# The first expert's second matrix rounded memory to memory, and the last row tile normed in halves

**Trace summary.** The page is one execution under the profiler, slowest core; times in us unless marked ns, Lnnn a source line. Parts: engine busy times, 40 slices in busy tenths (PEclk is TensorE's granted clock), DMA queues, the critical chain, the costliest instruction groups (busy, mean ns, idle before and its releaser), DMA issues.

```text
span 1090.2 us, 21113 instructions; the slowest of 8 cores (1081.2 to 1090.2 us)
## 1 busy us (share of the span) xinstructions
PE 978.6 (90%) x6505; PEld 521.5 (48%) x6505; DVE 508.1 (47%) x1233; ACT 520.7 (48%) x875; POOL 311.0 (29%) x429
## 2 busy tenths in 40 slices
PE   3999999999999999989825989999999999999990
PEld 1455565656655555545413444444444444444440
DVE  3566677677777767677653542121212020102452
ACT  2566676767776767678815413121222222131352
POOL 1123434444544442222101032131303130321144
PEclk9999999999999999999955999999999999999995
DMA  9995899979999998437799969999898989894993
GB/s 250 169 95 60 101 127 105 120 83 93 117 114 115 103 109 96 146 112 237 257 293 271 221 129 212 192 231 182 205 199 195 210 177 224 177 269 108 293 370 156
DMA packets 41691, 188.66 MB, mean 173 GB/s; under 512 B 5359, under 2 KB 5359, under 8 KB 32240
## 3 DMA queue, kind: packets, MB, share of 16 engines
q0 software_dynamic: 24880, 105.68, 63.5%
q1 hardware_dynamic: 16704, 81.62, 23.2%
HBM read 223.73 MB, written 71.30 MB: 271 GB/s over the span
## 4 chain that ended last, share of the span: by engine, by line
PE 77%; issue 6%; DVE 5%; DMA 5%; ACT 3%; POOL 2%; SPq 1%; DVEq 0%; another core or an unknown queue 0%; POOLq 0%; ACTq 0%
PE ps L1511 18%; PE ps L1537 16%; PE ps L524 14%; PE ps L569 5%; PE ps L1034 4%; PE ps L601 3%; PE ps L794 2%; PE ps L804 2%; DMA AR<-accd 2%; PE ps L898 1%; PE ps L945 1%; PE ps L1444 1%; DMA AR<-hsT 1%; DMA AR<-x1s,idxc 1%; PE ps L952 1%
## 5 line engine op out<-in xcount | busy, mean ns | idle before, releaser
L1511 PE MATMUL ps<-AR 128*128 128x512 bf16 x1024 | 228.6, 382 | 2.6 <-ACT AR L1622 2.6
L1537 PE MATMUL ps<-AR 128*128 128x512 bf16 x992 | 220.7, 379 | 2.2 <-ACT AR L1648 1.9
L524 PE MATMUL ps<-AR 128*128 128x512 bf16 x768 | 182.1, 380 | 0.1
L1648 ACT ACTIVATE AR<-ps 128x512 bf16<-128x512 f32 x128 | 75.5, 597 | 158.1 <-PE ps L1511 158.1
L1511 PEld LDWEIGHTS ps<-AR 128*128 128x128 bf16 x1024 | 94.1, 98 | 113.4 <-issue 6.6
L1537 PEld LDWEIGHTS ps<-AR 128*128 128x128 bf16 x992 | 94.1, 98 | 109.9 <-issue 2.8
L1622 ACT ACTIVATE AR<-ps 128x1024 bf16<-128x1024 bf16 x32 | 32.4, 1024 | 167.9 <-PE ps L1444 164.7
L524 PEld LDWEIGHTS ps<-AR 128*128 128x128 bf16 x768 | 71.6, 98 | 72.8 <-issue 2.5
L1575 DVE TENSOR_SCALAR AR<-ps,gcol 128x512 f32<-128x512 f32 x48 | 33.8, 746 | 135.7 <-PE ps L1537 127.5
L1692 POOL DMA_INDIRECT accd<-AR,idxc x24 | 38.2, 1590 | 148.8 <-DVE AR L1575 97.8
L558 DVE CAST AR<-ps 128x512 bf16<-128x512 f32 x96 | 65.8, 685 | 30.5 <-PE ps L524 30.4
(11 more groups left out here) (201 smaller groups left out, 1526.7 us busy)
## 6 DMA issues: line engine op xcount, KB each, us to landing
w<-w POOLq DMA_DIRECT2D x64, 512.0 KB, 15.5
AR<-w SPq DMA_DIRECT2D x32, 1024.0 KB, 12.6
AR<-w POOLq DMA_DIRECT2D x28, 1024.0 KB, 21.2
AR<-hs SPq DMA_DIRECT2D x16, 512.0 KB, 6.3
accd<-AR SPq DMA_DIRECT2D x16, 512.0 KB, 3.9
AR<-w SPq DMA_DIRECT2D x4, 2048.0 KB, 20.8
AR<-accd SPq DMA_DIRECT2D x16, 512.0 KB, 10.6
x1s<-AR SPq DMA_DIRECT2D x16, 256.0 KB, 2.8
```

Of the source, the lines that this page charges most:

```text
L524: mm = T.matmul(ps[:, 0:512], w[:, kk, 128 * (i % 2):128 * (i % 2 + 1)], g.hs_fm[b][:, 512 * kk:512 * (kk + 1)], start=(kk == 0), stop=(kk ...
L1511: mm = T.matmul(ps[:, 0:512], w1[:, kk, 128 * (m % 4):128 * (m % 4 + 1)], xe[:, KTOP * kk:KTOP * (kk + 1)], start=(kk == 0), stop=(kk == 7))
L1537: mm = T.matmul(pss[nh][:, 0:512], g.h_fm[kk][:, 128 * tm:128 * (tm + 1)], w2[:, kk % 4, 512 * nh:512 * (nh + 1)], start=(kk == 0), stop=( ...
L1648: A.activation(out=g.h_fm[m], in_=g.PS[(24 * e + m) % 6][:, 0:512], func=AF.Silu).then_inc(g.a_f1.sem, g.a_f1.up(e, m))
```

**Timings so far.**

| what | value |
|---|---|
| median of 3 runs | 1090.3 us (1089.15 to 1091.65) |
| profiled execution, its time | 1091.73 us |
| its span on the slowest core | 1090.2 us (cores: 1081.2 to 1090.2) |
| TensorE busy | 978.6 us (90%) |
| ScalarE busy | 520.7 us (48%) |
| VectorE busy | 508.1 us (47%) |
| GpSimd busy | 311.0 us (29%) |
| TensorE busy, 540 to 560 us | 3.88 of 20 us, granted clock 0.57 |
| TensorE busy, 560 to 580 us | 6.11 of 20 us, granted clock 0.50 |
| TensorE busy, 580 to 620 us | 32.49 of 40 us, granted clock 0.78 |
| share of transfers, 390 to 430 us | 1.02 |
| share of transfers, 430 to 470 us | 0.35 |

**Computes.**

```python
# x: [2048, 1024] per core, E = 8 experts, k = 512 rows per expert
o = delta_rule_and_ema(silu(conv(x @ Wq.T)), ..., x)        # 4 heads of 256, chunks along the rows
x1 = layernorm(x + rmsnorm(o) @ Wo.T)
probs = softmax(x1 @ choice_w.T)                             # [2048, 8]
G, I = top_k(probs.T, 512)                                   # each expert picks its rows
h = silu(x1[I] @ w1[e])                                      # 512x1024 @ 1024x2048
y = h @ w2[e]                                                # 512x2048 @ 2048x1024
out = layernorm(x1 + scatter_add(I, G * y))
```

**Modification.** The second matrix of expert 0 joins the memory-to-memory chunks, which become 72: units 2 to 5 issue five instead of four, and unit 14, which had none, issues four. The matrix is then loaded as bfloat16 in four pieces of 1 MB at the place of the float32 pieces; ScalarE's four roundings and their staging are gone. Of the last row tile, the statistics, the norm to bfloat16, the transposes, their evacuation and the logit matmuls go in two halves of 512 columns; its float32 norm comes after the evacuations of the transposes, and the evacuation of tile 14 comes ahead of the norm of tile 15.

```diff
 
 S, D, H, DK = 2048, 1024, 4, 256
 NCH, NT, E, KTOP, FF = 16, 16, 8, 512, 2048
-NPC = 64
+NPC = 72
 ADDED = 6
 PLAIN = 8
 EPS_L2, EPS_RMS, EPS_LN = 1e-6, 1e-5, 1e-5
...
 
     s = []
     for t in range(lo, hi):
-        s += [x for x in (("W", t, 0), ("N", t - 1), ("W", t, 1), ("X", t - 2), ("L", t - 3)) if 0 <= x[1] < NT]
+        turn = (("W", t, 0), ("N", t - 1), ("W", t, 1), ("X", t - 2), ("L", t - 3))
+        if t == NT:
+            turn = (("X", t - 2), ("N", t - 1), ("L", t - 3))
+        s += [x for x in turn if 0 <= x[1] < NT]
     return [(lo_slot(lo) + (i + 0.5) / len(s), x) for i, x in enumerate(s)]
 
 
...
     V.wait_ge(g.pe_wo.sem, g.pe_wo.at(t, nh))
     V.tensor_tensor(out=r[:, 512 * nh:512 * (nh + 1)], in0=r[:, 512 * nh:512 * (nh + 1)],
                     in1=g.PS[g.rot.place["W", t, nh]][:, 0:512], op=ALU.add).then_inc(g.v_res.sem, g.v_res.up(t, nh))
-    if nh == 1:
+    if t == NT - 1:
+        mv, st = g.lnmv[t % 4], g.lnst[t % 4]
+        V.wait_ge(g.v_res.sem, g.v_res.at(t, nh))
+        V.bn_stats(out=st[:, 6 * nh:6 * (nh + 1)], in_=r[:, 512 * nh:512 * (nh + 1)]).then_inc(
+            g.v_bn.sem, g.v_bn.up("x1", t, nh))
+        if nh == 1:
+            V.wait_ge(g.v_bn.sem, g.v_bn.at("x1", t, 1))
+            V.bn_aggr(out=mv[:, 0:2], in_=st[:, 0:12]).then_inc(g.v_mv.sem, g.v_mv.up("x1", t))
+    elif nh == 1:
         V.wait_ge(g.v_res.sem, g.v_res.at(t, 1))
         dve_norm(g, V, "x1", t, r, g.lnmv[t % 4])
 
...
 
 
 def pe_X(g, T, t):
-    n = g.rot.take(T, ("X", t), g.a_xf, t)
-    T.wait_ge(g.a_x1b.sem, g.a_x1b.at(t))
+    n = g.rot.take(T, ("X", t), g.a_xf, *((t, 0) if t == NT - 1 else (t,)))
+    T.wait_ge(g.a_x1b.sem, g.a_x1b.at(t, 0) if t == NT - 1 else g.a_x1b.at(t))
     for f in range(8):
+        if t == NT - 1 and f == 4:
+            mm.then_inc(g.pe_xp.sem, g.pe_xp.up(t, 0))
+            n = g.rot.take(T, ("X", t, 1), g.a_xf, t)
+            T.wait_ge(g.a_x1b.sem, g.a_x1b.at(t))
         mm = T.transpose(g.PSb[n][:, 128 * f:128 * (f + 1)], g.x1b[t % 4][:, 128 * f:128 * (f + 1)], g.c_identb[:, :])
     mm.then_inc(g.pe_xp.sem, g.pe_xp.up(t))
 
...
         d = g.d_x1b[t % 4]
         A.wait_ge(d.sem, d.at(t - 4))
         A.wait_ge(g.pe_xp.sem, g.pe_xp.at(t - 4))
+    if t == NT - 1:
+        for i in range(2):
+            A.activation(out=g.x1b[t % 4][:, 512 * i:512 * (i + 1)], in_=g.res[t % 6][:, 512 * i:512 * (i + 1)],
+                         func=AF.Identity, scale=mv[:, 3:4], bias=mv[:, 4:5]).then_inc(
+                             g.a_x1b.sem, g.a_x1b.up(t) if i == 1 else g.a_x1b.up(t, 0))
+        return
     A.activation(out=g.x1b[t % 4], in_=g.res[t % 6], func=AF.Identity, scale=mv[:, 3:4],
                  bias=mv[:, 4:5]).then_inc(g.a_x1b.sem, g.a_x1b.up(t))
+    act_x1f(g, A, t)
+
+
+def act_x1f(g, A, t):
+
+    mv = g.lnmv[t % 4]
     A.wait_ge(g.a_x1b.sem, g.a_x1b.at(t))
     A.activation(out=g.res[t % 6], in_=g.res[t % 6], func=AF.Identity, scale=mv[:, 3:4],
                  bias=mv[:, 4:5]).then_inc(g.a_x1f.sem, g.a_x1f.up(t))
 
 
 def act_X(g, A, t):
-    A.wait_ge(g.pe_xp.sem, g.pe_xp.at(t))
+    A.wait_ge(g.pe_xp.sem, g.pe_xp.at(t, 0) if t == NT - 1 else g.pe_xp.at(t))
     if t >= 2:
         A.wait_ge(g.pe_lg.sem, g.pe_lg.at(t - 2))
+    if t == NT - 1:
+        for i in range(2):
+            if i == 1:
+                A.wait_ge(g.pe_xp.sem, g.pe_xp.at(t))
+            A.activation(out=g.x1fm[t % 2][:, 512 * i:512 * (i + 1)],
+                         in_=g.PSb[g.rot.place[("X", t, 1) if i == 1 else ("X", t)]][:, 512 * i:512 * (i + 1)],
+                         func=AF.Copy).then_inc(
+                             g.a_xf.sem, g.a_xf.up(t) if i == 1 else g.a_xf.up(t, 0))
+        act_x1f(g, A, t)
+        return
     A.activation(out=g.x1fm[t % 2], in_=g.PSb[g.rot.place["X", t]][:, 0:1024],
                  func=AF.Copy).then_inc(g.a_xf.sem, g.a_xf.up(t))
 
...
 def pe_L(g, T, t):
     cw = g.cws.rearrange("p (kk m) -> p kk m", kk=8)
     ps = g.PS[g.rot.take(T, ("L", t), g.v_lg, t)]
-    T.wait_ge(g.a_xf.sem, g.a_xf.at(t))
+    T.wait_ge(g.a_xf.sem, g.a_xf.at(t, 0) if t == NT - 1 else g.a_xf.at(t))
     for f in range(8):
+        if t == NT - 1 and f == 4:
+            T.wait_ge(g.a_xf.sem, g.a_xf.at(t))
         mm = T.matmul(ps[:, 0:8], g.x1fm[t % 2][:, 128 * f:128 * (f + 1)], cw[:, f, :], start=(f == 0), stop=(f == 7))
     mm.then_inc(g.pe_lg.sem, g.pe_lg.up(t))
 
...
                 Q = 4 * e + kk // 4
                 if tm == 0:
                     T.wait_ge(g.a_f1.sem, g.a_f1.at(e, kk))
-                    if kk % 4 == 0 and e == 0:
-                        T.wait_ge(g.a_e0.sem, g.a_e0.at(Q))
-                    elif kk % 4 == 0:
+                    if kk % 4 == 0:
                         T.wait_ge(g.d_w2[Q % 6].sem, g.d_w2[Q % 6].at(Q))
                 w2 = g.w2r[Q % 6].rearrange("p (kk q) -> p kk q", kk=4)
                 for nh in range(2):
...
                  func=AF.Copy).then_inc(g.a_gx.sem, g.a_gx.up(e, c))
 
 
-def act_first(g, A, q):
-
-    if q == 0:
-        A.wait_ge(g.pe_V.sem, g.pe_V.at(NU - 1, 1))
-    A.wait_ge(g.d_e2[q % 3].sem, g.d_e2[q % 3].at(q))
-    A.activation(out=g.w2r[q], in_=g.ste[q % 3], func=AF.Copy).then_inc(g.a_e0.sem, g.a_e0.up(q))
-
-
 def act_moe(g, A):
     A.wait_ge(g.v_r2.sem, g.v_r2.at("sub"))
     A.activation(out=g.probs[:, :], in_=g.probs[:, :], func=AF.Exp).then_inc(g.a_exp.sem, g.a_exp.up())
     A.activation(out=g.orm[:, 1:2], in_=g.c_eps[:, 3:4], func=AF.Silu)
-    for q in range(3):
-        act_first(g, A, q)
     for i in range(4):
         act_gx(g, A, 0, i)
     for e in range(E):
...
                 A.wait_ge(g.pe_f2.sem, g.pe_f2.at(e - 1, 3))
             A.activation(out=g.h_fm[m], in_=g.PS[(24 * e + m) % 6][:, 0:512],
                          func=AF.Silu).then_inc(g.a_f1.sem, g.a_f1.up(e, m))
-            if e == 0 and m == 8:
-                act_first(g, A, 3)
             if e == E - 1 and m in (9, 11, 13, 15):
                 act_fin(g, A, m // 2 - 4)
         for i in range(4):
...
         Y.dma_start(out=g.w1r[q], in_=g.w116[0][q]).then_inc(g.d_e0[q].sem, g.d_e0[q].up(q))
 
 
-def sp_first_w2(g, Y, q):
-
-    if q == 3:
-        Y.wait_ge(g.a_e0.sem, g.a_e0.at(0))
-    d = g.d_e2[q % 3]
-    Y.dma_start(out=g.ste[q % 3], in_=g.w2[0][q]).then_inc(d.sem, d.up(q))
-
-
 def sp_moe(g, Y):
     sp_first_w1(g, Y)
     Y.wait_ge(g.d_cv[1].sem, g.d_cv[1].at(NPC - 1))
...
         Y.wait_ge(g.d_x1b[i].sem, g.d_x1b[i].at(NT - 4 + i))
     for t in range(NT - 6, NT):
         Y.wait_ge(g.d_x1f[t % 6].sem, g.d_x1f[t % 6].at(t))
-    for q in range(3):
-        sp_first_w2(g, Y, q)
+    for Q in range(4):
+        load_w2(g, Y, Q)
     for c in range(4):
         Y.wait_ge(g.d_ga[c].sem, g.d_ga[c].at(0))
-    sp_first_w2(g, Y, 3)
     for Q in range(4, 4 * E):
         load_w2(g, Y, Q)
 
...
 def chunk_of(w1, w2, x):
 
     j = x % 8
-    return (w1[0] if x < 8 else w2[x // 8])[j // 2][:, 2048 * (j % 2):2048 * (j % 2 + 1)]
+    return (w1[0] if x < 8 else w2[x // 8 - 1])[j // 2][:, 2048 * (j % 2):2048 * (j % 2 + 1)]
 
 
 def pool_cast(g, P, x):
...
                 pool_scale_wo(g, P, x[1] - 5)
         elif x[0] == "t":
             n, k = x[1:]
-            if k % 2 == 1 and n < 14:
-                pool_cast(g, P, 4 * n + max(0, n - 6) + k // 2)
-            if k == 8 and 6 <= n < 14:
-                pool_cast(g, P, 5 * n - 2)
+            if k % 2 == 1 and n < 15:
+                pool_cast(g, P, 4 * n + max(0, min(n, 14) - 2) + k // 2)
+            if k == 8 and 2 <= n < 14:
+                pool_cast(g, P, 5 * n + 2)
             if k in (2, 6):
                 for h, begin in enumerate((0, 3, 7), 1):
                     if begin <= n < begin + 3:
```

More of the change, by code:

```diff
@@ L85 @@
     ("a_x1b", 1), ("a_x1f", 1), ("pe_xp", 1), ("a_xf", 1), ("pe_lg", 1), ("v_lg", 1), ("a_exp", 1), ("v_r2", 1),
-    ("pe_r", 1), ("v_oh", 1), ("pe_ls", 1), ("v_ix", 1), ("v_rr", 1), ("a_e0", 1), ("v_s", 1), ("pe_s", 1),
+    ("pe_r", 1), ("v_oh", 1), ("pe_ls", 1), ("v_ix", 1), ("v_rr", 1), ("v_s", 1), ("pe_s", 1),
     ("pe_gx", 1), ("a_gx", 1), ("pe_f1", 1), ("a_f1", 1), ("pe_f2", 1), ("v_f2", 1), ("a_fin", 1),
@@ L90 @@
 SLOTS = [("d_hs", 4), ("d_w", 6), ("d_res", 6), ("d_x1b", 4), ("d_x1f", 6), ("d_w1", 6),
-         ("d_ga", 4), ("d_w2", 6), ("d_e0", 4), ("d_e2", 3), ("d_cv", 2), ("d_sc", 4), ("d_fl", 8)]
+         ("d_ga", 4), ("d_w2", 6), ("d_e0", 4), ("d_cv", 2), ("d_sc", 4), ("d_fl", 8)]
 HEADS = ["x_dg"]
@@ L219, in build_once @@
     g.d["fin"] = cols(own, D, 8) + lent
-    g.d["ste"] = [own[:, 0:4 * D], own[:, 4 * D:8 * D], ysc]
     for n, shp, dt in (
```

**Outcome.** Change in run time: +0.58%.

The changed kernel takes 1097.95 us where before takes 1091.31 us (medians of six runs each): the ratio is 1.0058, with a 95% interval from 1.0047 to 1.0069. It is slower by about 6.3 us. One of the six runs of each kernel fell into a slower state of the chip (1252.09 and 1248.57 us), and the ratio leaves these two out.

The account below looks back on a forecast made before the run. Between attention and the experts a serial chain, not matmuls, was taken to bound the kernel, from last row tile to first expert matmul. Gains 2.4 + 4.5 less 1.5 make 5.4 us, so 1084.9 us, range 1080.5 to 1089.3.

Parts of the forecast that it names:

- all three terms: Last row tile, gain 2.4 us; first expert's freed ScalarE and transfers, gain 4.5 us; eight more memory-to-memory chunks, cost 1.5 us.
- the one that was charged against the change: End of attention: four chunks issued in the last units, where residual rows are loaded, cost 1.5 us.
- Transfers run beside attention and nothing there waits for them, except at the end.: Attention: eight more chunks cost nothing except in the last units, where the residual rows are loaded.
- I put 1.5 us on that.: Attention's last units: four chunks, 15.5 us each to land against 6.3 for a row tile, cost 1.5 us.
- The halved tile: Last row tile before routing: shorter statistics, later float32 write and overlap by halves gain 2.4 us.
- Its three parts: Last row tile: one statistics pass off the path 0.65 us, float32 write moved behind 1.24, overlap by halves about 0.6.
- The freed ScalarE and transfers: First expert: gathered rows land about 3 us sooner beside the earlier start, evacuations follow one by one; gain 4.5 us.
- The strongest way to the other side: End of attention: chunks delay first residual tile 9 us, stalling VectorE; about 1092.4 us; slower by over 0.2% given 0.07.

**Why the prediction was wrong.**

Forecast was a gain of 5.4 us; measured is a loss of about 6.3 us. The signs of all three terms were right in the changed kernel; the size of the one that was charged against the change was wrong by seven times.

The main cause of the loss is the four memory-to-memory chunks (transfers that round the weights to bfloat16) that GpSimd now issues in unit 14 of attention's 16. They keep the transfers busy without a pause up to the loads of the first residual tiles, so on the slowest core these land after 19.4 us instead of 8.4. VectorE, which works in order, stops at the first residual add, attention's last units stop with it, and TensorE idles. Leaving out just these four chunks (half of expert 7's second matrix is then not rounded, and expert 6's is read in its place) took the kernel from 1097.95 to 1087.41 us, 10.4 us by the ratios to before (1.0058 and 0.9963). Keeping all 72 but issuing them before unit 14 gave 1087.73 us with nothing left out.

- **"Transfers run beside attention and nothing there waits for them, except at the end."** Right: with all 72 chunks issued before unit 14 they landed after 27.5 us in the median, and the kernel was 0.28% faster than before.
- **"I put 1.5 us on that."** This is the step that failed: the cost of the four late chunks, put at 1.5 us, measured 10.4 us. The prediction set two landing times against each other, 15.5 us for a chunk and 6.3 us for a residual tile, and came down to 1.5 us without a row for it. What mattered was whether the transfers are idle when the residual loads start. Before, they had been idle for some 14 us by then. In the changed kernel the four chunks filled this pause, the last two issued 5 us ahead of the loads, and for 5.7 us after their issue the loads moved nothing. The first residual add came 7.6 us later in the median of the cores (457.78 against 450.20), on the slowest core 10.3 us (460.15 against 449.84 on that core before).
- **The stop cost more than its length.** After 8.48 us of idle time TensorE, on the slowest core, ran eight 512-column matmuls in 3.57 us where the same eight had taken 1.89 us; the granted clock was 0.50 from 460 to 465 us, the lower of its two levels, 1.2 and 2.4 GHz, where the kernel before had 1.00 from 446 to 470 us. On all eight cores the first eight matmuls after the stop took 3.57 us. The way from the first residual add to the routing was 2.3 us longer than without these chunks (97.88 against 95.61 us); how much of that is the clock, no run separates. With the 6.6 us of delay (457.78 against 451.14) that is 8.9 us of the 10.4; 0.6 us more lie between the routing and the evacuations (medians need not add up to the last digit).
- **The halved tile, forecast 2.4 us.** Its three parts, 0.65, 1.24 and 0.6 us, add up to 2.5. It brought the routing forward by 1.6 us: from the last residual add to the routing it took 9.58 us before and 8.01 in the changed kernel. The statistics pass taken off VectorE won nothing, because ScalarE was still evacuating earlier tiles: the norm began 4.3 us after the last residual add with and without the halves. In the kernel before, with the float32 loads and ScalarE's roundings kept, the halved tile alone made it slower, 1093.72 us (ratio 1.0025). There the float32 store was moved behind, and the loads of the expert's weights, which are issued after it, began some 2 us later; that this is the cause is read from the traces, and a run that issued the first of these loads ahead of the store was slower still (1097.31 us, ratio 1.0050), so the cause stays open. Beside the bfloat16 loads, putting the tile back whole raised the ratio from 1.0058 to 1.0078, with overlapping intervals.
- **The freed ScalarE and transfers, forecast 4.5 us.** The mechanism was right, the size too large: from the start of the routing to the last evacuation of the gathered rows it took 41.98 us before and 39.32 us without the late chunks, a gain of 2.7 us (39.91 us and 2.1 in the changed kernel). On the traced cores the first gathered rows were transposed about 4 us sooner after the gather's issue (585.89 to 590.09 us, against 576.29 to 584.29), but the last piece only about 2 us sooner, at 595.40 us, waiting for its landing, so ScalarE's free time could not be used in full.
- **The strongest way to the other side** was named rightly: the added chunks hold the first residual tile, VectorE stalls in order, 1092.4 us. Its delay of 9 us was near the measured one, 7.6 us in the median and 10.3 on the slowest core. Its time was too low because the gains were about 4 us instead of 6.9, and because the stop cost 10.4 us in all.

By the Trainium skill's page "DMA: Bandwidth & Descriptors", section "Queues, rings and completion order", each transfer engine takes turns between the queues that have work. The trace agrees only from 452 us on: until 460 us GpSimd's queue had a share of 49.6% and the sync engine's 46.4%. For 5.7 us before, with the residual loads already issued, GpSimd's queue had all of it (100.8%); why the turns began so late, no run shows.

**What to carry to other kernels.**

In this kernel the background transfers cost nothing that shows while nobody waited for a transfer, though they landed after 27.5 us; their price, 10.4 us for four chunks, appeared at the first load that is waited for. It was more than the 6.6 us by which that load's user was held up, since the stopped engines lost more behind it. So look for the pause in the transfers ahead of such a load, count what fits into it, and put the rest at the front. A store that is moved back on one engine's path may stand ahead of the next loads in its queue: look at what the issuing queue waits for before calling it off the path. And a shorter step on one engine wins nothing where the next engine is still busy with other work.

**What was not expected of the hardware.**

- The memory-to-memory chunks fill the transfer engines at a low counted rate: before, from 400 to 430 us, a busy share of 1.02 went with 114 GB/s, while the residual loads and stores moved 227 GB/s at a share of 0.75 (446 to 460 us). The profile counts 512 KB for a chunk, which is what it writes in bfloat16; it reads twice that in float32, so counted by its reads the rate would be about 228 GB/s (an estimate). So 512 KB of a chunk is not to be weighed like 512 KB of a load.
- Six loads issued behind a backlog of another queue moved nothing for 5.7 us on the slowest core, and for at least 4 us on every core.
- A stop of 8.48 us at the end of attention took TensorE's granted clock from 1.00 to 0.50 (460 to 465 us, changed kernel, core 2); it was 0.97 from 465 to 470 us, and 1.00 from 470 to 480.
